# Spare transposes of the identity matrix on TensorE while it would wait, in an eight-core adaLN kernel

## The chip, the cores and the metric

The kernel runs on the eight cores of one Trainium2 chip. All cores run the same program on their own rotation of the input, with no exchange between them. The metric is the device time of the slowest core in microseconds; three runs of the kernel before gave a median of 1659.79 us (1658.9 to 1659.9).

## The reference, cut to what matters

Two blocks, each of an attention part and a feed-forward part, work on 4096 tokens of width 256. The first block's attention is four layers without a softmax, in which sums over all tokens stand between the projections and everything else:

```python
for i in range(4):
    q, k, v = x @ Wq[i] + bq[i], x @ Wk[i] + bk[i], x @ Wv[i] + bv[i]
    Q, K = elu(q) + 1, elu(k) + 1
    KV, Ksum = sum_tokens(K * v), sum_tokens(K)        # over all 4096 tokens
    V = Q * KV / (Q * Ksum + 1e-6)
    a = gelu(gelu(V @ Wo[i] + bo[i]))
    x = layernorm(a + x) * ln1_s[i] + ln1_b[i]
    x = layernorm(gelu(gelu(x @ W1[i] + b1[i]) @ W2[i] + b2[i]) + x) * ln2_s[i] + ln2_b[i]
# block 0 feed-forward: 8 experts (256 -> 512 -> 256), gates from a top-2 softmax
# block 1 attention: gated linear attention (a scan over tokens), RMS norm, output product
# block 1 feed-forward: the best of 4 experts (256 -> 1024), one output product, layernorm
```

Every part is wrapped in a layer norm, a scale and a shift from a modulation vector.

## The kernel before, in words

Activations lie with channels on the partitions, as two chunks of 128 (`KC`), and tokens along the free dimension. A product in full float32 accuracy is made of three fast ones (`products`, lines 121, 122 and 126): high weights by high values, low weights by high values, and, once the low values are ready, high weights by low values. So two input chunks and two output chunks take twelve matmuls.

A layer norm needs tokens on the partitions. TensorE turns the tile with the identity matrix as the moving operand's partner (`to_tokens`, line 135: 8 transposes for 512 tokens, 4 for 256), VectorE takes mean and variance from PSUM (`statistics`), GpSimd the inverse root (`deviation`), VectorE writes the normalised rows (`normalise`, line 214), and TensorE turns them back (`to_channels`, line 142). ScalarE then scales and shifts them out of PSUM. This loop over four engines is serial for one tile; where there is another tile to work on it lies beside that tile's products, where there is none TensorE waits twice, once for the sum ahead of the first turn and once for the rows ahead of the second.

The stages follow one another: `setup`, `layers`, `experts`, `gated_attention`, `routed_ffn`. Each writes one stream of instructions for each engine by hand; the engines meet in semaphores within a stage and in a barrier of all engines between stages. In `layers` each of the four layers first projects k, v and q of all nine tiles (`project`), sums, then starts the feed-forward pipeline in `prologue(L)`: output product of tile 0 (`product_a`), its two turns (`tokens_a`, `channels_a`), and then `turn(L, j)` for each tile j, which runs the feed-forward products of tile j beside the attention part of tile j+1. Tile 0 and tile 1 have 256 tokens, the others 512. Layer 3 computes only the 832 tokens that a core still needs, in two tiles (`WINDOW_TILES`, 320 and 512), and its projections leave no q products for the prologue (`fill(L)` is empty there).

After layer 3 each core has few tokens: 320 and 512 in `experts`, 512 in the stages behind it. In `gated_attention` the order on TensorE is: turn to tokens, back, products k, q and v, then a long wait for VectorE's scans, turn of `kh`, the small products with the states, turn of the normalised output, the output product (`project(4, GLA_O, ...)`). In `routed_ffn` it is: the two turns, the router product in plain float32 (line 2017), two tiny turns (lines 2021 and 2025) with VectorE's choice between them, the masks (line 2030), then the dense expert products, and the last two turns. PSUM has eight banks; the stages name theirs by number.

Of the kernel before, what the change touches and what calls it, by code (L numbers as in the profile page):

```python
# [29 lines left out]
P = 128  # L30
# [108 lines left out]
def to_channels(pe, ps, bank, yn, w, ident):  # L139
    for b, r in blocks(w):  # L140
        for c in range(KC):
            mm = pe.transpose(ps[:, bank + c, b * P:b * P + r], yn[0:r, b, c * P:(c + 1) * P], ident[0:r, 0:r])  # L142
    return mm

# [221 lines left out]
def layers(nc, m, io):  # L366

    ctx = ExitStack()
    with ctx:
# [9 lines left out]
        xcur, ps, ident, stage_a = m.xcur, m.ps, m.ident, m.stage_a  # L379
# [390 lines left out]
        def _(pe):  # L770
# [47 lines left out]
            def product_a(L, t):  # L818
                g, w = g_of(L, t), tiles(L)[t][1]
                pe.wait_ge(s["v_h_s"], KC * (g + 1))  # L820

                wait(pe, s["evac_a"], g)
                for c in range(KC):
                    products(pe, ps[:, 4 + c, 0:w], [(*wpair(W_O, k, D, c), v_h[:, k, 0:w], v_l[:, k, 0:w]) for k in range(KC)],
                             between=(lambda: pe.wait_ge(s["v_l_s"], KC * (g + 1))) if c == 0 else None).then_inc(s["wo_mm"], 1)

            def tokens_a(L, t):
                pe.wait_ge(s["y1_s"], g_of(L, t) + 1)
                to_tokens(pe, ps, 4, ga, tiles(L)[t][1], ident).then_inc(s["tr_a"], 1)
# [5 lines left out]
            def prologue(L):  # L835
                for u in fill(L):
                    product_of(L, "q", u)

                pe.wait_ge(s["low_s"], PARTS * (L + 1))
                pe.wait_ge(s["tot_s"], L + 1)  # L840
                product_a(L, 0)
                tokens_a(L, 0)
                channels_a(L, 0)

# [48 lines left out]
            for L in range(LAYERS):  # L893
                for u in range(NL):
                    project(L, u)
                prologue(L)
                for j in range(len(tiles(L))):
                    turn(L, j)
            tokens_b(LAYERS - 1, len(WINDOW_TILES) - 1)
            channels_b(LAYERS - 1, len(WINDOW_TILES) - 1)  # L900

# [218 lines left out]
def experts(nc, m, io, gate_rows):  # L1120
# [7 lines left out]
    with ctx:  # L1128
        sem = semaphores(nc, ctx)
        sb = lambda n, s, dt=F32: ctx.enter_context(nc.sbuf_tensor(n, s, dt))  # L1130
        x, ps, ident, xcur, nf, raw = m.wide, m.ps, m.ident, m.xcur, m.nf, m.we_raw
# [233 lines left out]
        def _(pe):  # L1365
# [105 lines left out]
            tokens(A)  # L1471
            channels(A)
            pe.wait_ge(s["wg_s"], 1)
# [23 lines left out]
            for q in range(NSTEPS * HC - 2, NSTEPS * HC):  # L1497
                second_product(q)

# [150 lines left out]
def gated_attention(nc, m, io):  # L1650
# [8 lines left out]
    with ctx:  # L1659
# [102 lines left out]
        def _(pe):  # L1762
# [7 lines left out]
            to_tokens(pe, ps, 0, x, T, ident).then_inc(s["tr"], 1)  # L1770
            pe.wait_ge(s["nm"], 1)
            to_channels(pe, ps, 2, yn, T, ident).then_inc(s["ch"], 1)
            pe.wait_ge(s["xs"], KC)
# [8 lines left out]

            pe.wait_ge(s["v_s"], 1)
# [27 lines left out]
            mm.then_inc(s["out_mm"], 1)  # L1811
            pe.wait_ge(s["on_s"], 1)
            to_channels(pe, ps, 6, on, T, ident).then_inc(s["oc_mm"], 1)

            pe.wait_ge(s["oh_s"], KC)
            project(4, GLA_O, o_h, o_l, s["ol_s"]).then_inc(s["y_mm"], 1)

# [70 lines left out]
def routed_ffn(nc, m, io, out):  # L1888
# [6 lines left out]
    with ctx:  # L1895
# [91 lines left out]
        def _(pe):  # L1987
# [23 lines left out]
            to_tokens(pe, ps, 4, x, T, ident).then_inc(s["tr_a"], 1)  # L2011
            pe.wait_ge(s["nm_a"], 1)
            to_channels(pe, ps, 4, tokens, T, ident).then_inc(s["back_a"], 1)
            pe.wait_ge(m.wr_in, 16)
# [7 lines left out]
            mm.then_inc(s["lt_mm"], 1)  # L2022
            pe.wait_ge(s["oh_s"], 1)
# [7 lines left out]
            mm.then_inc(s["mask_mm"], 1)  # L2031
            pe.wait_ge(s["b1_s"], 1)
# [5 lines left out]

            pe.wait_ge(s["y2_s"], 1)
            to_tokens(pe, ps, 6, f2, T, ident).then_inc(s["tr_b"], 1)  # L2040
            pe.wait_ge(s["nm_b"], 1)
# [124 lines left out]
```

## Time and profile before

| | us |
|---|---|
| median of three runs, slowest core | 1659.79 |
| the profiled execution, its own time | 1659.81 |
| its span on its slowest core (7), from first to last instruction | 1658.3 |
| the eight cores' spans | 1653.3 to 1658.3 |
| TensorE busy in the span | 1385.5 (84%) |

A row of the timeline gives start, duration, engine, line, operation, names, count, and in brackets the idle time ahead and what ended it; matmuls overlap, so the distance of starts, not the duration of one, is their price.

### The profile page before, as it was taken

How to read it: one execution, taken by the hardware profiler on the slowest of the kernel's cores; microseconds unless marked ns; L12 is line 12 of the kernel's file. 1: busy time of each engine (PE TensorE's matmuls, PEld its weight loads, DVE VectorE, ACT ScalarE, POOL GpSimd, SP SyncE). 2: the span in 40 equal slices, each digit the busy share in tenths (PEclk: the TensorE clock that was granted, in tenths of full speed). 3: DMA queues.
4: the chain of work that ended last, by engine and by line, in shares of the span. 5: the costliest groups of instructions: out<-in, count | busy, mean ns of one | idle time of the engine just before them, and what ended most of it. 6: DMA issues, size and time to landing. Idle time of an engine off the chain costs nothing. (4 is left out here: it accounts for less than half of the span.)

```text
span 1658.3 us, 22344 instructions; the slowest of 8 cores (1653.3 to 1658.3 us)
## 1 busy us (share of the span) xinstructions
PE 1385.5 (84%) x6702; PEld 1138.0 (69%) x6702; DVE 923.0 (56%) x1729; ACT 917.7 (55%) x1495; POOL 692.8 (42%) x527
## 2 busy tenths in 40 slices
PE   6896699998977799998975999989766799964496
PEld 6775577777766677777765777778655788754274
DVE  5567477652665676643665766644542566746311
ACT  2776465655874456566873565657543676533211
POOL 2533255445433354545422445455423584325111
PEclk9997799999997899999987999999877899977598
DMA  6110000000100000000100000000210333030000
GB/s 199 52 58 1 1 1 1 1 1 1 53 25 1 1 1 1 1 1 8 55 17 1 1 1 1 1 1 14 76 63 0 109 128 102 26 130 1 1 0 13
DMA packets 15804, 47.50 MB, mean 29 GB/s; under 512 B 1204, under 2 KB 6716, under 8 KB 12872
## 3 DMA queue, kind: packets, MB, share of 16 engines
q1 hardware_dynamic: 15688, 46.07, 8.8%
q8 instruction: 58, 0.95, 0.2%
q14 instruction: 58, 0.48, 0.1%
HBM read 45.52 MB, written 0.55 MB: 28 GB/s over the span
## 5 line engine op out<-in xcount | busy, mean ns | idle before, releaser
L569 POOL TENSOR_TENSOR h_l<-hf,h_h 128x512 fp32r<-128x512 f32 (+2 forms) x232 | 274.8, 1190 | 227.8 <-ACT h_h L726 227.8
L121 PE MATMUL ps<-x_h,whi 128*128 128x512 f32 (+2 forms) x824 | 323.2, 395 | 35.8 <-ACT x L689 20.9
L723 ACT ACTIVATE hf<-ps,prm 128x512 f32<-128x512 f32 (+2 forms) x232 | 149.0, 642 | 326.0 <-PE ps L126 204.7
L122 PE MATMUL ps<-x_h,wlo 128*128 128x512 f32 (+2 forms) x824 | 311.3, 381 | 0.0
L126 PE MATMUL ps<-x_l,whi 128*128 128x512 f32 (+2 forms) x824 | 248.4, 384 | 7.6 <-POOL x_l L537 4.5
L121 PEld LDWEIGHTS ps<-x_h,whi 128*128 128x128 f32 x824 | 166.2, 202 | 73.5 <-issue 48.6
L126 PEld LDWEIGHTS ps<-x_l,whi 128*128 128x128 f32 x824 | 155.5, 202 | 45.5 <-issue 20.1
L122 PEld LDWEIGHTS ps<-x_h,wlo 128*128 128x128 f32 x824 | 167.2, 203 | 23.2
L868 PE MATMUL ps<-h_h,whi 128*128 128x512 f32 (+2 forms) x464 | 174.6, 380 | 0.0
L869 PE MATMUL ps<-h_h,wlo 128*128 128x512 f32 (+2 forms) x464 | 173.4, 377 | 0.0
L872 PE MATMUL ps<-h_l,whi 128*128 128x512 f32 (+2 forms) x464 | 137.6, 378 | 30.5 <-POOL h_l L569 30.5
L1000 DVE RECIPROCAL V<-V 128x512 f32<-128x512 f32 (+2 forms) x50 | 155.6, 3112 | 4.9
L726 ACT ACTIVATE h_h<-ps,prm 128x512 fp32r<-128x512 f32 (+2 forms) x232 | 148.3, 639 | 0.0
L872 PEld LDWEIGHTS ps<-h_l,whi 128*128 128x128 f32 x464 | 85.0, 197 | 52.0 <-issue 37.0
L547 POOL TENSOR_TENSOR v_l<-V,v_h 128x512 fp32r<-128x512 f32 (+2 forms) x50 | 60.0, 1199 | 137.1 <-ACT v_h L672 137.1
L621 ACT ACTIVATE neg<-ps,nprm 128x512 f32<-128x512 f32 (+3 forms) x130 | 80.0, 641 | 47.1 <-PE ps L126 46.5
L868 PEld LDWEIGHTS ps<-h_h,whi 128*128 128x128 f32 x464 | 92.5, 199 | 15.7
L869 PEld LDWEIGHTS ps<-h_h,wlo 128*128 128x128 f32 x464 | 91.9, 198 | 15.8
L221 POOL TENSOR_TENSOR rstd_b<-veps_b,minus_half 128x4 f32<-128x4 f32 (+2 forms) x36 | 48.5, 1346 | 127.0 <-DVE veps_b L209 98.9
L537 POOL TENSOR_TENSOR x_l<-xcur,x_h 128x1024 fp32r<-128x1024 f32 (+3 forms) x32 | 67.7, 2120 | 78.9 <-DVE x_h L917 78.9
L221 POOL TENSOR_TENSOR rstd_a<-veps_a,minus_half 128x4 f32<-128x4 f32 (+2 forms) x37 | 36.8, 995 | 118.6 <-DVE veps_a L209 102.2
L922 DVE TENSOR_TENSOR f<-f,x 128x1024 f32<-128x1024 f32 (+2 forms) x29 | 42.4, 1463 | 73.5 <-ACT f L603 73.5
(324 smaller groups left out, 2837.5 us busy)
## 6 DMA issues: line engine op xcount, KB each, us to landing
xcur<-in_wmoe SPq DMA_DIRECT2D x9, 1024.0 KB, 5.0
stage_b<-in_wl SPq DMA_DIRECT2D x16, 320.0 KB, 3.1
wide<-in_wmoe SPq DMA_DIRECT2D x5, 1024.0 KB, 4.9
xt<-in_x SPq DMA_DIRECT2D x8, 512.0 KB, 7.7
stage_b<-in_wl SPq DMA_DIRECT2D x16, 256.0 KB, 2.7
xcur<-in_wf SPq DMA_DIRECT2D x4, 1024.0 KB, 10.9
wide<-in_wmod SPq DMA_DIRECT2D x2, 1536.0 KB, 14.0
stage_a<-in_wl SPq DMA_DIRECT2D x4, 768.0 KB, 5.3
```

Of the source, the lines that this page charges most:

```text
L121: pe.matmul(out, wh, mh, start=start and i == 0, stop=False)
L122: pe.matmul(out, wl, mh, start=False, stop=False)
L126: mm = pe.matmul(out, wh, ml, start=False, stop=stop and i == k - 1)
L221: return pool.tensor_tensor(rstd[:, 0:nb], veps[:, 0:nb], m.minus_half[:, 0:nb], ALU.pow)
L569: pool.tensor_tensor(h_l[:, n % R_HH, 0:w], hf[:, n % R_HF, 0:w], h_h[:, n % R_HH, 0:w].bitcast(F32), ALU.subtract).then_inc(s["h_l_s"], 1)
L621: act.activation(out[:, c, 0:w], ps[:, bank + c, 0:w], ACT.Relu, bias=vec(L, bias, c, nprm), scale=-1.0).then_inc(done, 1)
L723: act.activation(hf[:, n % R_HF, 0:w], ps[:, n % R_BANK, 0:w], ACT.Gelu_apprx_tanh, bias=vec(L, "b1", n))
L726: act.activation(h_h[:, n % R_HH, 0:w], ps[:, n % R_BANK, 0:w], ACT.Gelu_apprx_tanh, bias=vec(L, "b1", n)).then_inc(s["h_s"], 1)
L868: pe.matmul(ps[:, 2 + c, 0:w], wh, h_h[:, n % R_HH, 0:w], start=n == 0, stop=False)
L869: pe.matmul(ps[:, 2 + c, 0:w], wl, h_h[:, n % R_HH, 0:w], start=False, stop=False)
L872: mm = pe.matmul(ps[:, 2 + c, 0:w], weight(whi, W_2, n, D, c), h_l[:, n % R_HH, 0:w], start=False, stop=n == FC - 1)
L1000: dve.reciprocal(out, out).then_inc(s["rec_s"], 1)
```

## The change: a helper and 22 calls of it

`keep_busy` issues `count` transposes of the identity matrix into one bank of PSUM that nothing reads at that point. It waits for nothing and signals nothing. The calls stand ahead of waits of TensorE: in each layer's prologue, at the end of `layers`, at the start and the end of `experts`, and throughout `gated_attention` and `routed_ffn`. In all 599 matmul instructions, each with its load of weights, are added; no other engine's stream changes.

```diff
+def keep_busy(pe, ps, bank, ident, count):
+    for _ in range(count):
+        pe.transpose(ps[:, bank, 0:P], ident[:], ident[:])
...
                 pe.wait_ge(s["tot_s"], L + 1)
+                if not fill(L):
+                    keep_busy(pe, ps, 2, ident, 40)
                 product_a(L, 0)
+                keep_busy(pe, ps, 2, ident, 9)
                 tokens_a(L, 0)
+                keep_busy(pe, ps, 2, ident, 20)
                 channels_a(L, 0)
+                keep_busy(pe, ps, 2, ident, 9)
...
+            keep_busy(pe, ps, 4, ident, 12)
             tokens_b(LAYERS - 1, len(WINDOW_TILES) - 1)
+            keep_busy(pe, ps, 4, ident, 28)
             channels_b(LAYERS - 1, len(WINDOW_TILES) - 1)
+            keep_busy(pe, ps, 4, ident, 14)
...
             tokens(A)
+            keep_busy(pe, ps, 0, ident, 22)
             channels(A)
+            keep_busy(pe, ps, 0, ident, 15)
...
             for q in range(NSTEPS * HC - 2, NSTEPS * HC):
                 second_product(q)
+            keep_busy(pe, ps, 7, ident, 16)
...
             to_tokens(pe, ps, 0, x, T, ident).then_inc(s["tr"], 1)
+            keep_busy(pe, ps, 6, ident, 30)
             pe.wait_ge(s["nm"], 1)
             to_channels(pe, ps, 2, yn, T, ident).then_inc(s["ch"], 1)
+            keep_busy(pe, ps, 6, ident, 22)
             pe.wait_ge(s["xs"], KC)
...
             mm.then_inc(s["v_mm"], 1)
 
+            keep_busy(pe, ps, 2, ident, 100)
             pe.wait_ge(s["v_s"], 1)
             pe.wait_ge(s["kh_s"], 1)
...
             mm.then_inc(s["out_mm"], 1)
+            keep_busy(pe, ps, 6, ident, 24)
             pe.wait_ge(s["on_s"], 1)
             to_channels(pe, ps, 6, on, T, ident).then_inc(s["oc_mm"], 1)
 
+            keep_busy(pe, ps, 0, ident, 12)
             pe.wait_ge(s["oh_s"], KC)
             project(4, GLA_O, o_h, o_l, s["ol_s"]).then_inc(s["y_mm"], 1)
+            keep_busy(pe, ps, 0, ident, 12)
...
             to_tokens(pe, ps, 4, x, T, ident).then_inc(s["tr_a"], 1)
+            keep_busy(pe, ps, 0, ident, 30)
             pe.wait_ge(s["nm_a"], 1)
             to_channels(pe, ps, 4, tokens, T, ident).then_inc(s["back_a"], 1)
+            keep_busy(pe, ps, 0, ident, 14)
...
             mm.then_inc(s["lt_mm"], 1)
+            keep_busy(pe, ps, 0, ident, 10)
             pe.wait_ge(s["oh_s"], 1)
...
             mm.then_inc(s["mask_mm"], 1)
+            keep_busy(pe, ps, 0, ident, 6)
             pe.wait_ge(s["b1_s"], 1)
...
+            keep_busy(pe, ps, 4, ident, 12)
             pe.wait_ge(s["y2_s"], 1)
             to_tokens(pe, ps, 6, f2, T, ident).then_inc(s["tr_b"], 1)
+            keep_busy(pe, ps, 4, ident, 28)
             pe.wait_ge(s["nm_b"], 1)
             to_channels(pe, ps, 6, tokens2, T, ident).then_inc(s["back_b"], 1)
```

TensorE's stream in the prologue of layer 3, as a difference (a plus stands before what the changed kernel adds; `whi` and `v_l` are the weights and values of `product_a`, `ga` the tile that is turned). The first row is the end of the projections, the last the start of the first feed-forward product.

```order
 L126 MATMUL ps<-x_l,whi 128x192 x2
+L149 MATMUL ps<-ident 128x128 x40
 L121 MATMUL ps<-v_h,whi 128x320
...
 L126 MATMUL ps<-v_l,whi 128x320 x2
+L149 MATMUL ps<-ident 128x128 x9
 L135 MATMUL ps<-ident,ga 128x128 x4
 L135 MATMUL ps<-ident,ga 64x128 x2
+L149 MATMUL ps<-ident 128x128 x20
 L142 MATMUL ps<-ident,ga 128x128 x4
 L142 MATMUL ps<-ident,ga 128x64 x2
+L149 MATMUL ps<-ident 128x128 x9
 L121 MATMUL ps<-x_h,whi 128x320
```

Nothing has changed places: the spare transposes (line 149 of the changed kernel) stand between the old instructions. Layers 0 to 2 have the same without the forty, with 256 tokens and four transposes a turn.

The same for the end of `layers` and the start of `experts` (`f` and `r_yn` are the tiles that are normalised, the branches are the stage's end).

```order
+L149 MATMUL ps<-ident 128x128 x12
 L135 MATMUL ps<-ident,f 128x128 x8
+L149 MATMUL ps<-ident 128x128 x28
 L142 MATMUL ps<-ident,f 128x128 x8
...
+L149 MATMUL ps<-ident 128x128 x14
...
 L135 MATMUL ps<-ident,wide 128x128 x4
 L135 MATMUL ps<-ident,wide 64x128 x2
+L149 MATMUL ps<-ident 128x128 x22
 L142 MATMUL ps<-ident,r_yn 128x128 x4
 L142 MATMUL ps<-ident,r_yn 128x64 x2
+L149 MATMUL ps<-ident 128x128 x15
 L121 MATMUL ps<-n_h,wg_h 128x320
```

Fourteen of them stand ahead of the barrier between the two stages, so the barrier has to wait for them too.

## Rows read from the trace of the kernel before

**Rows 1.** The page: span, TensorE's busy time, granted clock in 40 slices (tenths).

```profile
span 1658.3 us, 22344 instructions; the slowest of 8 cores (1653.3 to 1658.3 us)
...
PE 1385.5 (84%) x6702; PEld 1138.0 (69%) x6702; DVE 923.0 (56%) x1729; ACT 917.7 (55%) x1495; POOL 692.8 (42%) x527
...
PEclk9997799999997899999987999999877899977598
```

**Rows 2.** Windows, core 7, layer 0 after its prologue; busy us (count) by engine, clock.

```profile
139.60:144.60 5.00, 4.96 (x22) 4.92 (x23) 4.79 (x6) 3.77 (x9) 1.71 (x3) 0.50 0.00 0
144.60:154.70 10.10, 10.09 (x85) 9.88 (x84) 4.16 (x9) 7.38 (x17) 6.28 (x9) 1.00 0.01 2
```

**Rows 3.** Timeline of TensorE, core 7, prologue and turn 0 of layer 0.

```profile
131.50 1.09 PE L135 MATMUL ps<-ident,ga 128*128 128x128 f32 x4 [2.23 <-DVE ga L1011]
136.27 1.09 PE L142 MATMUL ps<-ident,ga 128*128 128x128 f32 x4 [3.69 <-DVE ga L214]
139.64 0.55 PE L121 MATMUL ps<-x_h,whi 128*128 128x256 f32 x1 [2.28 <-ACT x L689]
...
151.96 0.60 PE L135 MATMUL ps<-ident,ga 128*128 128x128 f32 x4
```

**Rows 4.** Timeline of TensorE, core 0, in `setup`.

```profile
22.25 3.50 PE L142 MATMUL ps<-ident,xn 128*128 128x128 f32 x16
25.58 0.95 PE L296 MATMUL ps<-sc,wide 128*128 128x1 f32 x8
27.53 1.06 PE L142 MATMUL ps<-ident,xn 128*128 128x128 f32 x8 [1.00 <-ACT xcur L283]
```

**Rows 5.** Timeline of ScalarE, core 7, the table load ahead of layer 0's turn 0.

```profile
139.41 1.28 ACT L694 ACT_TABLE_LOAD   x1
```

**Rows 6.** Timeline of TensorE, core 7, prologue of layer 3.

```profile
1199.73 0.61 PE L121 MATMUL ps<-v_h,whi 128*128 128x320 f32 x1 [9.68 <-ACT v_h L672]
...
1211.39 1.49 PE L142 MATMUL ps<-ident,ga 128*128 128x128 f32 x6 [4.77 <-DVE ga L214]
```

**Rows 7.** Timeline of TensorE, core 7, from the last layer's norm to the end.

```profile
1271.49 1.94 PE L135 MATMUL ps<-ident,f 128*128 128x128 f32 x8 [3.00 <-DVE f L922]
1279.03 1.94 PE L142 MATMUL ps<-ident,f 128*128 128x128 f32 x8 [5.59 <-DVE f L214]
...
1291.13 1.49 PE L142 MATMUL ps<-ident,r_yn 128*128 128x128 f32 x6 [4.60 <-DVE r_yn L214]
1296.01 0.61 PE L121 MATMUL ps<-n_h,wg_h 128*128 128x320 f32 x1 [3.39 <-DVE n_l L1524]
...
1481.41 1.94 PE L142 MATMUL ps<-ident,g_yn 128*128 128x128 f32 x8 [5.61 <-DVE g_yn L214]
1517.65 1.94 PE L135 MATMUL ps<-ident,wide 128*128 128x128 f32 x8 [18.98 <-DVE wide L1857]
1536.70 1.94 PE L142 MATMUL ps<-ident,g_yn 128*128 128x128 f32 x8 [5.02 <-DVE g_yn L1877]
1556.35 1.94 PE L142 MATMUL ps<-ident,wide 128*128 128x128 f32 x8 [5.66 <-DVE wide L214]
1561.32 3.55 PE L2017 MATMUL ps<-f_x,stage_a 128*128 128x512 f32 x4 [3.03 <-ACT f_x L1960]
...
1570.42 2.04 PE L2030 MATMUL ps<-f_ohT,f_sel 4*128 4x512 f32 x4 [0.93 <-ACT f_ohT L1967]
...
1649.45 1.94 PE L142 MATMUL ps<-ident,wide 128*128 128x128 f32 x8 [5.83 <-DVE wide L214]
```

**Rows 8.** Windows, core 7, the output product of `gated_attention` (columns as in rows 2).

```profile
1541.30:1546.80 5.50, 5.46 (x12) 3.77 (x12) 0.66 (x1) 0.00 (x0) 0.00 (x0) 0.50 0.00 0
```

**Rows 9.** Timeline of TensorE, core 7, six matmuls of the q product.

```profile
1494.28 0.39 PE L121 MATMUL ps<-g_xh,gla_h 128*128 128x512 f32 x1
...
1495.64 0.28 PE L121 MATMUL ps<-gla_h,g_xh 128*128 128x256 f32 x1
```

**Rows 10.** Timeline of ScalarE, core 7, behind the k product.

```profile
1487.40 3.72 ACT L1723 ACTIVATE wf_h<-xcur 128x2048 fp32r<-128x2048 f32 x2
1493.16 1.03 ACT L1732 ACTIVATE wide<-ps 128x1024 f32<-128x1024 f32 x1 [2.04 <-PE ps L126]
```

## The prediction

> **What bounds the kernel now.** I read the page first. TensorE is busy for 84% of the span, and its granted clock is at or near full in most of the 40 slices but falls to 7 or even 5 tenths in some: about slices 4 and 5, again at 13, at 21 and 22, at 30 to 32, and from slice 36 on [rows 1]. So the kernel is bound by TensorE in its long stretches, which run at full clock already, and by something else where the clock is low. To see by what, I took windows around one low place and the timeline of TensorE in them.
>
> In layer 0 the place is the prologue. TensorE has one tile of 256 tokens and nothing beside it, so it waits 2.23 us for the sum, turns it, waits 3.69 us for the normalised rows, turns them back, and waits 2.28 us for ScalarE before the first feed-forward product [rows 3]. The waits are the serial loop over four engines and would be there at any clock. But both turns take 1.09 us for four transposes, against 0.60 us for the same four at 151.96, and the first products after them run at half clock: 22 matmuls in 5.0 us, 0.227 us each, where the 85 behind them take 10.1 us, 0.119 us each [rows 2, 3]. That is the cost of the clock: work on the chain that ends last, done at half speed because TensorE had waited ahead of it. Later stages repeat it with 512 tokens: eight transposes take 1.94 us, and the waits are 3.00, 5.59, 4.60, 3.39, 5.61, 5.02, 5.66, 3.03 and 5.83 us, and one of 18.98 us [rows 7].
>
> **What the change adds, and what one transpose costs.** 599 transposes. Their price is in core 0's rows: sixteen back to back take 3.50 us at the low clock (0.213 us from start to start with the last one's tail taken off), and eight take 1.06 us at the full one (0.112 us by the same reckoning) [rows 4]. I take 0.107 to 0.112 us at full clock. So all of them cost about 65 us of TensorE at full clock and 128 us at half, and the change is worth something only if they lie in waits and hold the clock.
>
> Do they hold it? In core 0's rows the sixteen transposes run at the low clock, and the very next group, eight single-column matmuls, takes 0.95 us at full speed, as do the transposes after it (1.06 us, where a low clock gives 1.94 us for eight) [rows 4, 7]. What the engine did before the clock rose was transposes alone. So transposes of float32 tiles can bring the clock up, and I take it that they also hold it. The Trainium skill says the opposite: "TensorE: Matmul & The Clock Gate", Part 4 on the PE-mode transpose, says that the full clock does not engage for transpose mode, which it says does not count as TensorE being busy in the same way. By that rule none of the added instructions would help and the sum would be the slow rival's below; core 0's rows speak against it.
>
> The other open point is the waits that they fill only in part. At full clock 9, 20 and 9 transposes take 1.0, 2.2 and 1.0 us of waits of 2.23, 3.69 and 2.28 us: 1.2 to 1.5 us stay empty, which I take as short enough. In the last stages 28 take 3.0 of 5.59 us and 3.0 of 5.83 us, 30 take 3.2 of 5.61 us and of 5.66 us, 22 take 2.4 of 4.60 us, 24 take 2.6 of 5.02 us: 2.2 to 2.8 us stay empty [rows 3, 7]. The clock was already low by 136.27 after a first wait of 2.23 us [rows 3], so such remainders may lose it, on some cores and not on others; what follows a loss is a burst of transposes that brings it back. I count these places with a part of their gain.
>
> **The sum, place by place** (core 7's times; a gain counts where the loop over the engines, or TensorE itself, is what ends last).
>
> 1. Layers 0 to 2, prologue. Two turns at 0.60 instead of 1.09 us: 1.0 us. The first products: 22 matmuls at 0.119 instead of 0.227 us would give 2.4 us, but ScalarE takes a part back: its table load of 1.28 us ends only at 140.7 and comes forward by no more than the turns' 1.0 us [rows 2, 3, 5]. I take 1.4 us of it. Together 2.4 us a layer, 7.2 us. Bounds: 1.0 us (the turns alone) to 3.4 us a layer, 3.0 to 10.2 us.
> 2. Layer 3. The same with 320 tokens: the second turn of six takes 1.49 us and would take about 0.85, `product_a` (12 matmuls behind a wait of 9.68 us) would lose some 1.3 us, and the first products about 1.5 us [rows 6]. Forty transposes at full clock last 4.3 us of the 9.68, so the clock has time to fall again before `product_a`, and the 20 behind the first turn fill 2.2 of 4.77 us. I take 2.3 us, between 0.6 and 3.4.
> 3. End of `layers` and start of `experts`. Two turns of eight from 1.94 to 1.07 us: 1.75 us. The turn of six: 0.65 us. The router product and the first expert product behind it: about 1.7 us, estimated as the six 320-column matmuls of the router at half their price (0.27 us from start to start now) and as many again. The first turn in `experts` gives nothing, since VectorE is still adding tile B. Together 4.1 us held throughout; I take 3.3.
> 4. `gated_attention`, front. The turn: 0.87 us. The k product: twelve matmuls of 512 columns take 5.46 us at half clock and 2.7 at full (six from 1494.28 to 1495.64 take 1.36 us), but behind them ScalarE is busy with a weight split of 3.72 us until 1491.12 and waits only 2.04 us more [rows 8 to 10]; so at most 0.87 + 2.04 = 2.9 us in all. I take 2.0.
> 5. The hundred transposes last 10.7 us of a wait of 18.98 us [rows 7]; 8 us stay empty, the clock falls before `kh` is turned, as now, and I count nothing.
> 6. `gated_attention`, end. Turn 0.87 us, output product from 5.46 to about 2.9 us [rows 7 to 9], together 3.4 us; I take 2.7.
> 7. `routed_ffn`, front. Turn 0.87 us, the router product 3.55 to 1.8 us, the masks 2.04 to 1.1 us [rows 7], the tiny turn 0.4: 4.0 us; I take 3.1. The first expert products behind give nothing: VectorE makes the masked inputs one by one and they wait for it.
> 8. The last two turns: 1.94 to 1.07 us for the second, 0.2 for the first, which is mostly warm already: 1.1 us; I take 0.8 [rows 7].
>
> Sum 7.2 + 2.3 + 3.3 + 2.0 + 2.7 + 3.1 + 0.8 = 21.4 us. From this comes about 1 us where a burst falls into a stretch of low clock and outlasts its wait. That leaves 20.4 us: the profiled execution's 1659.81 becomes 1639.4 us, and since it lies within 0.02 us of the median of the runs, the forecast is 1639.5 us. Held everywhere, the sum is 7.2 + 3.4 + 4.1 + 2.9 + 3.4 + 4.0 + 1.1 = 26.1 us, 1633.7 us; with the first term at its upper bound 3 us less, 1631.
>
> No other engine gets work, no DMA moves in order, and no bank gets a reader. The long stretches bound by TensorE stay as they are and begin earlier.
>
> **The rivals.** *The clock is lost again in the remainders.* If 2 us of emptiness costs the clock on the slowest core in nearly every place, the layers keep their 7.2 us, layer 3 keeps 1, and the places 3 to 8 keep about 3 us in all. For it: the waits left over are not shorter than the 2.23 us behind which the clock was low. Against it: each burst behind a fall brings it back before the next products. Gain about 11 us, 1649 us. 18%.
>
> *Slower: transposes do not hold the clock.* Then each burst runs at 0.213 us and some outlast their waits, and what stands behind is late on the serial loop: 20 take 4.3 us of 3.69, three times 0.6; 28 take 6.0 us of 5.59, 0.4; 30 take 6.4 us of 5.61 and 5.66, 0.8 and 0.7; 100 take 21.3 us of 18.98, 2.3; 28 of 5.83 and 24 of 5.02, 0.1 each: 6.2 us, and the burst of 12 ahead of a barrier about 1 more [rows 3, 7]. 1667 us. It decides where a burst at half clock is longer than its wait. For it: the skill's rule, and that these are all ones and zeros, not data. Against it: rows 4. 7%.
>
> *No change.* The early places could be hidden: if VectorE's reciprocals for the next tiles end last behind the prologue, the gain of term 1 shrinks, and the rest could meet falls. For both at once I see little, since VectorE's own chain starts behind the first turn. Within 0.2%: 5%.
>
> *More.* Clock held everywhere and the second half of layer 0's first products gained too: below 1633 us, 5%.
>
> **How the numbers follow.** The forecast's own case, 1633 to 1647 us, has 65%. With the rival of lost clock the range reaches to 1653, and to 1631 at the bound of term 1: 1631 to 1653 us for 8 in 10. A measurement of this kernel can tell about 0.2% (3.3 us) from no change. Faster by more than that: 88%; within it 5%; slower 7%.
>
> **What would show each step right or wrong.** In the profile of the changed kernel the granted clock is 1.00 through the prologues of layers 0 to 2, the four transposes of a turn take about 0.60 us there, and the waits ahead of the second turn are 3.69 us less the burst of 2.2. The bursts of 20 and 28 take about 2.2 and 3.1 us; 4.3 and 6.0 would be the slow rival. In the last stages the turns of eight take about 1.07 us where the clock held. The 100 end long before `kh` is there and the turn behind them is at low clock. What would make the forecast wrong is above all the size of what the remainders lose, then a layer that gives back its 2.4 us to VectorE or ScalarE before its long stretch starts.

## The result and the profile after

The changed kernel takes 1642.6 us (median of 4 runs, 1640.7 to 1643.1) where the kernel before took 1659.79: a ratio of 0.9896, 95% interval 0.9876 to 0.9915, or 17.2 us less. The forecast was 1639.5 us in a range of 1631 to 1653.

In some executions of nearly every kernel here, the one before too, two or more cores show a lower granted clock than the others and the execution is longer, by 5 to over 100 us; such executions are left out of the medians below and such cores out of the means over cores, while the ratios of e3, e5, e6, e8 and e11 still contain the mildest of them.

The page of the changed kernel has TensorE busy for 88% instead of 84%, with 599 more matmul instructions and 50 us more busy time, and two slices of the clock under 8 tenths where nine were [rows 1].

```profile
span 1640.6 us, 23542 instructions; the slowest of 8 cores (1632.9 to 1640.6 us)
...
PE 1435.9 (88%) x7301; PEld 1189.7 (73%) x7301; DVE 926.9 (56%) x1729; ACT 917.0 (56%) x1495; POOL 693.0 (42%) x527
...
PEclk9998799999998899999997999999999999998899
```

In layer 0 the prologue's bursts run at 0.109 us a transpose from start to start (20 in 2.35 us, with the tail of the last one), both turns at 0.63 us instead of 1.09, and the first product at full clock. Timeline of TensorE, core 7, to be laid beside [rows 3]:

```profile
130.44 0.63 PE L135 MATMUL ps<-ident,ga 128*128 128x128 f32 x4 [1.25 <-DVE ga L1025]
130.91 2.35 PE L149 MATMUL ps<-ident 128*128 128x128 f32 x20
134.76 0.63 PE L142 MATMUL ps<-ident,ga 128*128 128x128 f32 x4 [1.50 <-DVE ga L220]
...
137.67 0.36 PE L121 MATMUL ps<-x_h,whi 128*128 128x256 f32 x1 [1.30 <-ACT x L695]
```

Windows of core 7 (us, TensorE's busy time and count, granted clock, DMA): the stretch at 139.6, at 0.50 before [rows 2], is at 1.00; the low clock now begins at 155.5, in the turns behind the prologue.

```profile
124.00:139.00 15.00, 10.00 (x73) 1.00 0.00 0
139.60:144.60 5.00, 4.69 (x39) 1.00 0.02 3
155.50:169.10 13.60, 7.08 (x30) 0.50 0.00 1
```

In the last stages, to be laid beside [rows 7], the picture is mixed. A turn of eight that took 1.94 us takes 1.06 where the burst ahead of it left 1.7 us of the wait or less, on every core. Where it left 2.2 us or more it takes anything from 1.06 to 1.94 us, and the length of what is left does not decide alone: behind 2.25 us two of the eight cores are slow, behind 2.54 us three (1.70 to 1.74 us), behind 2.40 us all eight (1.53 to 1.94 us). The hundred are followed by 8.93 us of wait and a turn at the low clock. Timeline of TensorE, core 7:

```profile
1261.31 1.06 PE L135 MATMUL ps<-ident,f 128*128 128x128 f32 x8 [1.69 <-DVE f L936]
...
1267.97 1.72 PE L142 MATMUL ps<-ident,f 128*128 128x128 f32 x8 [2.54 <-DVE f L220]
...
1470.00 1.06 PE L142 MATMUL ps<-ident,g_yn 128*128 128x128 f32 x8 [1.40 <-DVE g_yn L220]
...
1485.42 11.08 PE L149 MATMUL ps<-ident 128*128 128x128 f32 x100
1505.42 1.94 PE L135 MATMUL ps<-ident,wide 128*128 128x128 f32 x8 [8.93 <-DVE wide L1880]
...
1535.43 3.44 PE L149 MATMUL ps<-ident 128*128 128x128 f32 x30
1541.27 1.94 PE L142 MATMUL ps<-ident,wide 128*128 128x128 f32 x8 [2.40 <-DVE wide L220]
...
1546.24 1.95 PE L2042 MATMUL ps<-f_x,stage_a 128*128 128x512 f32 x4 [0.72 <-ACT f_x L1983]
...
1553.76 2.04 PE L2056 MATMUL ps<-f_ohT,f_sel 4*128 4x512 f32 x4 [0.94 <-ACT f_ohT L1990]
```

To see where the time came from I compared the starts of VectorE's 1729 instructions one by one in the two traces, core by core, with the difference set to zero at 120 us, ahead of the first prologue, and took the median of the eight cores. VectorE has the same instructions in the same order in both, and every serial loop passes through it. Worked from all rows of the timelines, by the terms of the prediction:

| term | stretch (core 7's times of before) | expected | measured, median core | core 7 |
|---|---|---|---|---|
| 1 | layers 0 to 2, to 1188 | 7.2 | 5.6 | 8.0 |
| 2 | layer 3, to 1243 | 2.3 | 1.4 | 1.1 |
| 3 | end of `layers`, start of `experts`, to 1307 | 3.3 | 4.3 | 2.1 |
| 4, 5 | `gated_attention` to the scaled keys, to 1516 | 2.0 | 1.6 (2.6 by 1498, 1.0 given back) | 0.0 |
| 6 | its end, to 1547 | 2.7 | 3.3 | 2.9 |
| 7 | `routed_ffn`, front, to 1573 | 3.1 | 1.9 | 1.6 |
| 8 | last turns | 0.8 | 1.3 | 1.0 |
| sum | | 21.4, less 1 | 19.4 | 16.6 |

A row of the median column is what the median of the cores' shifts grew by in the stretch. The cores gain unequal amounts, 16.5 us on core 0 and 23.2 on core 2, since each has its falls of the clock in other places. Core 7, from whose rows the prediction was worked, is the slowest in both traces. Its span is 17.7 us shorter, but 1.1 us of that lies ahead of 120 us, where nothing was added: that part is chance.

### The profile page after: what moved, and what is told of

Same layout as the page of the kernel before. It is cut to its first block and busy times, and to the rows that moved or that the text cites. A ratio compares the mean times of both kernels' runs of the same rounds, so it can differ in the third digit from the quotient of the medians.

```text
span 1640.6 us, 23542 instructions; the slowest of 8 cores (1632.9 to 1640.6 us)
## 1 busy us (share of the span) xinstructions
PE 1435.9 (88%) x7301; PEld 1189.7 (73%) x7301; DVE 926.9 (56%) x1729; ACT 917.0 (56%) x1495; POOL 693.0 (42%) x527
## 5 line engine op out<-in xcount | busy, mean ns | idle before, releaser
L121 PE MATMUL ps<-x_h,whi 128*128 128x512 f32 (+2 forms) x824 | 318.8, 391 | 32.3 <-ACT x L695 16.5
L122 PE MATMUL ps<-x_h,wlo 128*128 128x512 f32 (+2 forms) x824 | 307.1, 377 | 0.0
L121 PEld LDWEIGHTS ps<-x_h,whi 128*128 128x128 f32 x824 | 162.4, 197 | 70.5 <-issue 46.0
L126 PEld LDWEIGHTS ps<-x_l,whi 128*128 128x128 f32 x824 | 152.5, 197 | 46.9 <-issue 21.1
L122 PEld LDWEIGHTS ps<-x_h,wlo 128*128 128x128 f32 x824 | 163.1, 198 | 23.1
```

The source lines that it names most:

```text
L121: pe.matmul(out, wh, mh, start=start and i == 0, stop=False)
L122: pe.matmul(out, wl, mh, start=False, stop=False)
L126: mm = pe.matmul(out, wh, ml, start=False, stop=stop and i == k - 1)
```

## The experiments

Twelve kernels ran. The table has, for each, the median run time with the number of runs, the ratio with its interval, and a second measure that is finer than the slowest core: the mean span of the cores whose mean granted clock lies within 0.018 of the upper ones, less the same mean of the kernel before, run beside it on the same chip: 1655.4 us for e1 to e4, 1656.1 for e5 to e8, 1657.9 for e9 and e10, 1656.4 for e11 and e12, from 80 to 122 spans. Three chips were used (e5 to e10 share one), and between the two groups on the same chip the kernel before differs by 1.8 us; so 1 us between kernels of different groups tells little.

| run | median us (runs) | ratio to before | mean core, us to before |
|---|---|---|---|
| e5, the change again | 1642.0 (4) | 0.9921 [0.9887, 0.9956] | -19.0 |
| e1, prologues of layers 0 to 2 alone | 1653.5 (8) | 0.9962 [0.9948, 0.9976] | -5.6 |
| e2, one column | 1761.7 (3) | 1.0605 [1.0576, 1.0634] | +99.4 |
| e3, all bursts longer | 1641.1 (4) | 0.9898 [0.9872, 0.9923] | -19.5 |
| e6, the last six longer | 1640.3 (4) | 0.9892 [0.9853, 0.9932] | -21.1 |
| e8, without the hundred | 1641.1, 1645.0 (2) | 0.9889 [0.9852, 0.9927] | -18.3 |
| e4, GpSimd's splits in four | 1643.0 (5) | 0.9891 [0.9865, 0.9916] | -20.0 |
| e7, GpSimd's splits behind | 1634.3 (4) | 0.9836 [0.9810, 0.9862] | -28.7 |
| e9, bursts in the turns | 1642.4 (5) | 0.9877 [0.9854, 0.9900] | -20.8 |
| e11, the same, one moved | 1633.2 (3) | 0.9871 [0.9838, 0.9903] | -28.0 |
| e10, e6 + e7 + e9 | 1631.3 (4) | 0.9812 [0.9784, 0.9839] | -31.7 |
| e12, e6 + e7 + e11 | 1624.0 (4) | 0.9777 [0.9764, 0.9790] | -38.8 |

**The repeat (e5).** The measure for e6 to e8 on their chip.

> The changed kernel itself, unchanged, as the measure for the other three kernels beside it on the same chip: both theories expect 1640 to 1643 us and a ratio to the kernel before of 0.990.

1642.0 us, and 19.0 us less on the mean core: the result stands.

**The layers alone (e1).** Every other burst is set to 0.

```diff
-                keep_busy(pe, ps, 2, ident, 20)
+                keep_busy(pe, ps, 2, ident, 20 if fill(L) else 0)
```

> Of the change only the bursts of 9, 20 and 9 in the prologues of layers 0 to 2 are kept. The theory that each prologue's 2.4 us is gained and kept: 5.6 us less (what VectorE's starts showed as a median over the cores behind layer 2), so a ratio of 0.9966, with 0.9955 to 0.9985 for the slowest core. The rival that the stages behind take back what the layers gain, or that VectorE's chain hides it: within 0.1% of before.

The ratio is 0.9962, 6.3 us. VectorE's shift on the median core at 1188 us is 5.9 us, against 5.6 in the changed kernel, and it stays within 0.5 us of that to the end. So here a gain in an early layer is carried through all later stages, and on the median core term 1 is 6 us and not 7.2.

**Busy, but with one column (e2).** Does keeping TensorE occupied do it, or what it is occupied with?

```diff
-        pe.transpose(ps[:, bank, 0:P], ident[:], ident[:])
+        pe.matmul(ps[:, bank, 0:1], ident[:], ident[:, 0:1], start=True, stop=True)
```

> Every spare transpose becomes a product of the identity with one column of it (128x1): the same load of weights and as long on the engine (0.21 us from start to start at the low clock, 0.12 at the full one, as the modulation's products in the setup), but one column instead of 128. The theory that the clock follows what is streamed: the clock is lost as before in all those places and the bursts of 20, 28, 30 and 100 run at 0.21 us and outlast some waits, 1660 to 1668 us. The rival that any occupation of TensorE keeps the clock: 1642 us as with the transposes.

Both were wrong on the size: it is 100 us slower. Each of these float32 matmuls is two instructions in the trace. Timeline and windows of TensorE, core 7:

```profile
128.18 2.06 PE L149 MATMUL ps<-ident 128*128 128x1 f32 x18
...
131.04 7.25 PE L149 MATMUL ps<-ident 128*128 128x1 f32 x40
138.15 1.09 PE L142 MATMUL ps<-ident,ga 128*128 128x128 f32 x4
...
1298.62 11.95 PE L149 MATMUL ps<-ident 128*128 128x1 f32 x56
1310.43 1.95 PE L142 MATMUL ps<-ident,f 128*128 128x128 f32 x8
```

```profile
128.20:132.50 4.30, 3.97 (x38) 0.99 0.00 0
132.50:146.10 13.60, 13.60 (x65) 0.50 0.00 1
1296.50:1344.00 47.50, 44.62 (x205) 0.50 0.12 44
```

At full clock nine take 2.06 us, 0.23 each, twice a transpose; at half clock 28 take 11.95 us, 0.43 each, and they outlast the waits (there is no wait ahead of the turns at 138.15 and 1310.43). And the clock fell in the middle of a burst, with TensorE busy for all of the 13.6 us that followed, and stayed at half for 47.5 us in which it was busy for 44.6. So occupation is not what counts; what TensorE does before the clock falls, here, is load weights and move one column. (The edit changes the number of columns and also makes a plain matmul of a transpose; which of the two loses the clock no run separates.) VectorE's starts put the 100 us at the bursts: the median core is 48 us behind the kernel before at 1307 us, still 48 us at 1474, behind the experts' long stretch that has no burst in it, and 100 us at the end.

**Longer bursts everywhere (e3)** and **in the last six places alone (e6)**. In e3 the bursts outside the prologues of layers 0 to 2 are 1.2 to 2.3 times as long (the two of 9 in layer 3 stay); in e6 only those in `routed_ffn` and at the end, 30 to 48, 14 to 24, 10 to 20, 6 to 14, 12 to 20, 28 to 48.

```diff
-            keep_busy(pe, ps, 0, ident, 30)
+            keep_busy(pe, ps, 0, ident, 48)
```

> The bursts outside the prologues of layers 0 to 2 are made longer, so that at full clock they leave some 0.5 us of each wait (28 to 46 or 48, 30 to 48, 22 to 38 or 36, 24 to 42, 100 to 165, 40 to 66, and the short ones in proportion). The theory that falls of the clock in the remainders cost what was missing, and that the turn of kh and the state products can be had at full clock too: 5 to 8 us less than the changed kernel, 1635 to 1638 us, granted clock 1.00 almost throughout from layer 3 on. The rival that longer bursts are late themselves, above all where one is issued at the low clock (48 take 10 us there): 1643 us or more.

> Only the last six bursts are longer: 30 to 48, 14 to 24, 10 to 20, 6 to 14, 12 to 20 and 28 to 48. Theory: the front of routed_ffn gave 1.7 us where 3.1 were predicted because a remainder of 3 us and more behind the burst of 30 lets the clock fall under the norm's turn and its products; longer bursts reach to the end of the wait, the stretch from the GLA's end to the router's products comes out 1.2 to 2 us shorter than in the changed kernel, and the time is 1640 to 1641. Rival: the stretch is VectorE's and ScalarE's own chain, the turns at full clock only wait longer for it, and the stretch and the time are those of the changed kernel within 0.5 us.

In e3 nothing is gained as a whole (0.5 us on the mean core), where 5 to 8 us were expected: that theory failed. In e6 it is 2.1 us on the mean core and, by VectorE's shift, 1.7 us on the median core from the end of `gated_attention` on; the medians of the slowest core, 1640.3 against 1642.0, would hardly have told the two apart. The rows show how. Timeline of TensorE, core 7, e6:

```profile
1532.64 5.40 PE L149 MATMUL ps<-ident 128*128 128x128 f32 x48
1538.47 1.06 PE L142 MATMUL ps<-ident,wide 128*128 128x128 f32 x8 [0.43 <-DVE wide L220]
...
1549.66 1.16 PE L2056 MATMUL ps<-f_ohT,f_sel 4*128 4x512 f32 x4 [0.94 <-ACT f_ohT L1990]
```

The remainder ahead of the norm's turn is 0.43 instead of 2.40 us and the turn takes 1.06 instead of 1.94 us, and on the other seven cores it takes 1.06 or 1.07 us too; the masks take 1.16 instead of 2.04 us. Of the 1.7 us some 1.0 comes in the front of `routed_ffn`, which is what term 7 lacked, and 0.7 at the last turns.

**Without the hundred (e8).** The count 100 becomes 0.

> The burst of 100 is left out and nothing else. As predicted for it, it is worth nothing: some 9 us of wait follow it, in which the clock falls anyway; time and each stretch as in the changed kernel within 0.5 us. Rival: it carries the clock over the turn of the queries that follows, and without it 1 to 2 us are lost: 1643 to 1645.

On the median core VectorE starts later than in the changed kernel by the same amount ahead of the stretch (2.9 us at 1487, gathered in the stages before) and behind it (2.7 at 1515): nothing lost, nothing gained, though single cores lose up to 1.6 us or gain up to 1.2. The mean core's 0.7 us against e5 is small beside that. The two run times, 1641.1 and 1645.0 us, fit both the theory and its rival; the trace decides for the theory.

**GpSimd's splits (e4, e7).** In `gated_attention` 1.0 us was given back, and I looked for what holds VectorE there. Timelines of VectorE and of GpSimd, core 0: first of the kernel before, then of the changed one.

```profile
1491.86 1.83 DVE L1829 TENSOR_SCALAR g_a<-g_a 128x1024 f32<-128x1024 f32 x1 [9.04 <-ACT g_a L1736]
...
1496.36 6.59 DVE L1843 TENSOR_TENSOR_SCAN g_pr<-g_a,g_starts 128x512 f32<-128x512 f32 x2
1502.87 6.56 DVE L1846 TENSOR_TENSOR_SCAN g_pr<-g_a,g_starts 128x512 f32<-128x512 f32 x2
```

```profile
1485.13 3.51 DVE L1852 TENSOR_SCALAR g_a<-g_a 128x1024 f32<-128x1024 f32 x1 [7.35 <-ACT g_a L1753]
...
1491.33 9.97 DVE L1866 TENSOR_TENSOR_SCAN g_pr<-g_a,g_starts 128x512 f32<-128x512 f32 x2
1501.22 2.31 DVE L1869 TENSOR_TENSOR_SCAN g_pr<-g_a,g_starts 128x512 f32<-128x512 f32 x2
...
1478.93 9.16 POOL L1731 TENSOR_TENSOR xcur_r<-xcur,wf_h 128x2048 fp32r<-128x2048 f32 x2 [9.33 <-ACT wf_h L1740]
1490.28 9.93 POOL L1731 TENSOR_TENSOR xcur_r<-xcur,wf_h 128x2048 fp32r<-128x2048 f32 x2 [2.19 <-ACT wf_h L1740]
```

Two scans take 2.31 us when GpSimd is idle and 9.97 us beside its two splits, ending a little after them; the tensor_scalar of 3.51 us ends with the split that began before it. So VectorE stands behind whole GpSimd operations, and TensorE's 1 or 2 us of earlier work only move it to an earlier place in the same queue: the tensor_scalar grew from 1.83 to 3.51 us. The Trainium skill has this rule in "SBUF — State Buffer", section "SBUF: two separate sides": VectorE (in a two-port mode, or with two SBUF inputs) and GpSimd share a pair of ports as an exclusive lock, for whole instructions (with two SBUF inputs only against a GpSimd operation that reads SBUF). These rows agree: 9.97 us for two scans beside the splits, 2.31 us without.

In e4 the five splits are cut into four pieces of 512 columns each:

```diff
-                pool.tensor_tensor(m.wf_low[p], m.wf_raw[p], m.wf_h[:, p * WF_PIECE:(p + 1) * WF_PIECE].bitcast(F32), ALU.subtract).then_inc(s["wf_lo"], 1)
+                for i in range(0, WF_PIECE, T):
+                    e = pool.tensor_tensor(m.wf_low[p][:, i:i + T], m.wf_raw[p][:, i:i + T],
+                                           m.wf_h[:, p * WF_PIECE + i:p * WF_PIECE + i + T].bitcast(F32), ALU.subtract)
+                e.then_inc(s["wf_lo"], 1)
```

> The changed kernel with GpSimd's five weight splits of 2048 columns in the gated attention cut into four of 512 each; TensorE is as in the changed kernel. The theory that VectorE is held behind a whole operation of GpSimd (1.2 us operations take 3.5 and 5.45 us while one of 4.6 to 5.4 us runs) and that this took back 1 us of the gain there: VectorE's scans and the operation ahead of them together become shorter, 2 to 6 us less than the changed kernel. The rival that it is the same amount of blocking in smaller pieces: within 1 us of 1642.6 us.

Timeline of VectorE, core 0, e4:

```profile
1482.50 0.69 DVE L1855 TENSOR_SCALAR g_a<-g_a 128x1024 f32<-128x1024 f32 x1 [7.35 <-ACT g_a L1756]
...
1487.17 3.38 DVE L1869 TENSOR_TENSOR_SCAN g_pr<-g_a,g_starts 128x512 f32<-128x512 f32 x2
1490.47 4.38 DVE L1872 TENSOR_TENSOR_SCAN g_pr<-g_a,g_starts 128x512 f32<-128x512 f32 x2
1494.77 2.21 DVE L1876 TENSOR_TENSOR wide<-wide,g_pr 128x1024 f32<-128x1024 f32 x1
```

The tensor_scalar is back at 0.69 us and the scans take 7.8 us together, but the products behind them grow (the first from 1.19 to 2.21 us), since the same GpSimd work now lies beside them. The stretch from the tensor_scalar's start to the scaled queries' end is 20.0 us instead of 22.1 on core 0, and the time, 1643.0 us, is the rival's: the cut moves the contention, it doesn't remove it. (The 1.0 us of the mean core to e5 is between two chips.) So e7 keeps GpSimd away: the first two splits are cut, and the other three wait until VectorE has written the scaled queries. The burst of 100 is 78.

```diff
                 pool.wait_ge(s["wf_hi"], p + 1)
+                if p == 2:
+                    pool.wait_ge(s["qt_s"], 1)
+                step = T if p < 2 else WF_PIECE
```

> GpSimd cuts its first two weight splits into four, and starts the other three only when VectorE has written the last of the scaled queries; the burst of 100 is 78, as VectorE should be done sooner. Theory: in the GLA VectorE is held behind whole GpSimd operations. The tensor_scalar of 3.5 us goes back to 0.7, the four scans of together 12.3 us to 4.8, and the three products behind them stay at 3.7 (they grew to 7.7 when the splits were only cut up). Up to the scaled queries that is 8 to 10 us, and what lies behind (masks, states, read from the accumulators) isn't held, as one split already lies beside it now: time 1632 to 1636. Rival: the GLA's front is bound by something else two steps on, such as ScalarE's splits or the norm's deviation, which must queue behind three splits of 4.5 us on GpSimd: it comes 0 to 6 us later than its input and the time is 1638 to 1643.

(GLA is `gated_attention`.) Timelines of VectorE and GpSimd, core 0, e7, and below them of TensorE, core 7:

```profile
1478.45 0.69 DVE L1858 TENSOR_SCALAR g_a<-g_a 128x1024 f32<-128x1024 f32 x1 [7.35 <-ACT g_a L1759]
...
1483.12 2.32 DVE L1872 TENSOR_TENSOR_SCAN g_pr<-g_a,g_starts 128x512 f32<-128x512 f32 x2
...
1490.17 1.22 DVE L1889 TENSOR_TENSOR g_qt<-g_qt,g_pr 128x1024 f32<-128x1024 f32 x1
...
1491.53 9.02 POOL L1735 TENSOR_TENSOR xcur_r<-xcur,wf_h 128x2048 fp32r<-128x2048 f32 x2 [8.32 <-DVE g_qt L1889]
1500.52 4.54 POOL L1735 TENSOR_TENSOR wide_r<-wide,wf_h 128x2048 fp32r<-128x2048 f32 x1
1505.24 1.01 POOL L227 TENSOR_TENSOR rstd_b<-veps_b,minus_half 128x4 f32<-128x4 f32 x1 [0.18 <-DVE veps_b L1903]
```

```profile
1483.44 8.68 PE L149 MATMUL ps<-ident 128*128 128x128 f32 x78
1494.53 1.17 PE L135 MATMUL ps<-ident,wide 128*128 128x128 f32 x8 [2.41 <-DVE wide L1886]
```

From the tensor_scalar's start to the scaled queries' end it is 22.1 us in the changed kernel, 20.0 in e4 and 12.9 here; two scans take 2.32 us. The three splits end at 1505.06, just as the norm's deviation comes due, so the rival's queue costs nothing. The time is 1634.3 us, in the range of the first theory. Core 7's TensorE waited 18.98 us for the scaled keys in the kernel before [rows 7] and 20.0 us, burst included, in the changed one (1485.42 to 1505.42); here it is 11.1 us (1483.44 to 1494.53). So 8 to 9 us of that wait, almost half, was neither VectorE's work nor the clock.

**Bursts in the turns (e9, e11).** Behind the prologues the clock is low again for some 27 us per layer. TensorE waits 5.50 us there for the first tile's feed-forward output, then turns it in 1.09 us instead of 0.6. Timeline of TensorE, core 7, changed kernel:

```profile
165.26 1.09 PE L135 MATMUL ps<-ident,f 128*128 128x128 f32 x4 [5.50 <-DVE f L936]
```

In e9 a burst goes ahead of that turn, and one ahead of the eighth tile's:

```diff
-                pe.wait_ge(s["y2_s"], g + 1)
-
                 wait(pe, s["evac_b"], g)
                 if t == 0 and fill(L):
                     pe.wait_ge(*read_of(L, "q", fill(L)[2]))
+                if fill(L) and t in (0, END):
+                    keep_busy(pe, ps, 6, ident, 34)
+                pe.wait_ge(s["y2_s"], g + 1)
```

> Added to the changed kernel: bursts of 34 in layers 0 to 2 ahead of the transposes of the first and of the last tile's feed-forward output, where TensorE still waits 5.5 and 4.0 us per layer. Theory: part of what the prologues gained is given back in turns 0 and 1, since the clock falls there all the same (0.50 for 27 us of the first 80 us behind each prologue on core 7); where TensorE's products are what VectorE and GpSimd wait for next, a filled wait is worth the cold work behind it, 1.1 to 0.6 us of transposes and some 1.3 us of products: about 2 us per layer and 0.5 at the last tile, together 5 to 8 us, and the time is 1634 to 1637. Rival: in the turns VectorE's and GpSimd's own work sets the pace, TensorE only waits longer in the next hole (6.7 us for a low part on GpSimd), and the time is within 1 us of the changed kernel's; bursts too long cost up to 1 us per layer: 1641 to 1645.

The first burst works, the second doesn't: I had put it at the wrong tile. Timeline of TensorE, core 7, e9:

```profile
159.70 5.17 PE L149 MATMUL ps<-ident 128*128 128x128 f32 x34
165.31 0.63 PE L135 MATMUL ps<-ident,f 128*128 128x128 f32 x4 [0.43 <-DVE f L937]
...
384.37 1.94 PE L135 MATMUL ps<-ident,f 128*128 128x128 f32 x8 [3.94 <-DVE f L937]
...
411.48 3.87 PE L149 MATMUL ps<-ident 128*128 128x128 f32 x34
415.19 1.04 PE L135 MATMUL ps<-ident,f 128*128 128x128 f32 x8
```

At 159.70 a burst fills a wait and the turn behind it is at full clock. At 384.37 the seventh tile's turn still waits 3.94 us. At 411.48 the burst stands ahead of work that was ready, and delays it: the median core has 2.4 us behind turn 1 of layer 0 and 1.3 us by the end of the sums of layer 1; on the way to layer 3's projections 2.9 us are lost at once (at 1140 us). In e11 the condition is `t in (0, END - 1)`.

> The bursts of 34 in the turns again, but the second one ahead of the seventh tile's transposes, where TensorE does wait 4 us, in place of the eighth's, where it doesn't wait (there the burst cost 1.2 to 3.4 us per layer and took back what the first one had gained). Theory: what the first burst gave (2.4, 1.5 and 1.4 us, as read behind turn 1) stays, and 0.3 to 0.5 us per layer come on top: 1635.5 to 1638, some 6 us under the changed kernel. Rival: the turns' gain is absorbed in the long turns behind them: 1640 to 1642.

```profile
163.74 0.63 PE L135 MATMUL ps<-ident,f 128*128 128x128 f32 x4 [0.45 <-DVE f L937]
...
378.54 3.88 PE L149 MATMUL ps<-ident 128*128 128x128 f32 x34
382.68 1.06 PE L135 MATMUL ps<-ident,f 128*128 128x128 f32 x8 [0.26 <-DVE f L937]
```

Timeline of TensorE, core 7, e11. 1633.2 us, and 9.0 us less than e5 on the mean core, more than expected: 3 us per layer. The clock in the turns is part of the path that ends last, and the rival is refuted. Not all of it is kept in every execution: in the profiled one VectorE on the median core is 9.5 us ahead of the changed kernel at 1188 us and 5.7 at the end, and cores 0, 1 and 6 lose 4 to 7 us in `experts`; no run tells why.

**Together (e10, e12).** e6's counts, e7's GpSimd, the hundred at 108 and the bursts of e9 or of e11.

> The version that the runs point to: the changed kernel with GpSimd's splits moved behind the scaled queries, the burst of 100 made 108 so that it reaches them, the last six bursts longer, and the bursts of 34 in the turns of layers 0 to 2. If the gains add: 8 (splits), 2 (last bursts), 1 to 2 (the turn of the scaled keys at full clock), and what the bursts in the turns bring by themselves (5 to 8 or nothing): 1623 to 1631. Rival: the gains overlap or the slowest core shows only part of them: 1631 to 1635.

> The combined version with the same move of the second burst. Its run before gave 1632.6, 2 us under the version with GpSimd's splits moved alone; without the cost of the eighth tile's bursts 4 to 6 us more should be gained: 1625 to 1629. Rival as for the other kernel: 1631 to 1633.

1631.3 and then 1624.0 us: the combined version is 37 us under the kernel before and, on another chip than that one's, 18 us under the changed one, with ranges that don't touch (1622.4 to 1625.7 against 1640.7 to 1643.1). The gains nearly add: 2.1 + 9.7 + 9.0 = 20.8 us on the mean core expected over e5, 19.8 measured.

## Why the prediction was right where it was, and where not

1. *Transposes of float32 hold the clock.* Right. The whole change rests on it: in layers 0 to 2 all 48 turns of the prologues, on eight cores, take 0.63 us, behind 1.25 to 1.51 us of wait, and the clock is 1.00 through them. The rule of the Trainium skill ("TensorE: Matmul & The Clock Gate", Part 4, PE-mode transpose), that the full clock doesn't engage for transpose mode, does not hold for these. Core 0's rows of the kernel before [rows 4] had said so of the rise. Of the holding the same trace had a warning that was not weighed: from 28.87 to 42.00 us core 0 alternates eight transposes with eight one-column matmuls, busy for 11.79 of 13.13 us, at 0.50. By e2 the one-column matmuls in the mix are the likely reason, though no run tests the mix. It is not mere occupation, as e2 shows: TensorE was busy for 13.60 of 13.60 us at 0.50.
2. *Term 1, 7.2 us.* The mechanism was right. On core 7, whose rows it was priced from, it came to 8.0 us; on the median core it was 1.6 us too high: 5.6 in the trace, 5.6 to 6.3 in e1 by the three measures. On core 7 the turn of the second tile's attention part comes 2.36 us earlier, as reckoned (2.4). But on other cores part is lost in the turns behind, where the clock falls in another place than before: core 0 has 1.8 us behind turn 0 and 0.7 by turn 2. A price from one core was taken for all. That the turns' low clock is worth 9 us by itself, e11 showed; I had read only the prologue.
3. *Term 2, 2.3 us,* came to 1.4, inside its bounds; *term 3, 3.3 us,* to 4.3, a little over the 4.1 of everything held; *term 6, 2.7 us,* to 3.3; *term 8, 0.8 us,* to 1.3. Together 10.3 us where 9.1 were expected. On core 7 terms 2 and 3 came to 3.2 us, where 5.6 were expected: the median hides it.
4. *Term 4, 2.0 us.* Measured 1.6 on the median core and nothing on core 7, for a reason that the prediction did not have. It looked for ScalarE's split behind the k product and named no GpSimd; what took 1.0 us back is VectorE standing behind GpSimd's splits. Of the wait of 18.98 us that I took as given, almost half was this (e7).
5. *Term 5, nothing for the hundred.* Right on the median core (e8); the turn behind it takes 1.94 us, as foretold.
6. *Term 7, 3.1 us.* This term, with term 2, fell furthest short for its size: 1.9 us. The router product gained (3.55 to 1.95 us), but on core 7 the norm's turn and the masks stayed at 1.94 and 2.04 us (the turn is slow on all eight cores, 1.53 to 1.94 us, the masks on five). I had seen the remainder of 2.4 us behind the burst of 30 and taken three quarters of the gain all the same; for the masks I had counted the clock as held over three short waits (0.88, 1.11 and 0.94 us) with next to nothing between them. e6 filled them, and some 1.0 us of the missing 1.2 came back.
7. *The rival of lost remainders,* 1649 us, is what happened in single places (terms 2 and 7, the second turn at 1267.97) but not in nearly all. *The slow rival* fell with point 1. The forecast was 3.1 us too low. On the median core the terms sum to 19.4 us instead of 20.4: terms 1, 2, 4 and 7 were short by 4.1 us and terms 3, 6 and 8 over by 2.1. The larger part of the 3.1 is that the slowest core gained less than the median one: core 7's terms sum to 16.6 us, with term 4 worth nothing there, and its span shrank by 17.7 only with 1.1 us from ahead of the first added transpose. So the time came close with the help of errors that offset each other.

What stays open: why e3's longer bursts between layer 3 and `gated_attention` brought nothing. In its profiled execution cores 2 to 5 ran at a lower clock for a stretch (last section); on the other four, 0, 1, 6 and 7, VectorE is behind the changed kernel at 1474 us by -0.4, 2.8, 4.8 and -0.5 us. Cores 1 and 6 are behind by 1.6 and 2.8 us already at 1240 us, in layer 3, and by 2.8 and 3.9 us at 1286, so the loss begins in the first stretch with longer bursts; which of them costs what, no run tells.

## What to carry to other kernels

Low clock behind a wait on the critical path can be bought back with spare transposes if they reach nearly to the end of the wait. In the changed kernel 1.7 us or less left ahead of a turn kept the clock every time, and 2.2 us or more lost it in some places and on some cores; but three shorter waits in a row with little between them (0.88, 1.11 and 0.94 us, ahead of the masks) went with a low clock on five of the eight cores. Check each place in the trace for the wait it is meant to fill: one tile further a burst of 3.9 us cost 2.9 us. Ask of every engine in a long wait what it stands behind: here almost half of the longest wait of the last stages was GpSimd work that could be done a few microseconds later. And price a change over all cores: core 7 gained 8.0 us in the layers where the median core had 5.6, and nothing in `gated_attention`'s front where it had 1.6.

## What the runs showed of the hardware

- A third level of the granted clock. In the profiled execution of e3 cores 2 to 5 run the experts' matmuls at 0.81 for 159 us while cores 0, 1, 6 and 7 have full clock. Window of TensorE on core 2:

```profile
1328.00:1486.00 158.00, 156.75 (x745) 0.81 0.29 75
```

  These cores' spans are 10 to 16 us longer than the others'. The kernel before may have it too: two of its runs are at 1666 and 1667 us, with cores 4 and 5 or 2 and 3 behind at mean clocks of 0.892 to 0.899, where the others have 0.904 or more. The level itself is not on record for these, but the longer bursts need not be the cause.
- A float32 matmul of one column costs 0.23 us at full clock and 0.43 us at half, twice a transpose of 128 columns at either level, and doesn't keep the clock up (e2).
- Beside a GpSimd subtraction of 2048 columns a VectorE scan of 512 columns takes about 5 us instead of 1.2, and one product 2.21 instead of 1.19 us beside pieces of 512 columns (e4).
